# Graph network's attention: value and output weights multiplied into one, and the last stage's groups run over two buffers

## The chip, the cores and the metric

One core of one Trainium2 chip runs the whole kernel. The metric is the device time of one execution in microseconds (us); a lower time is better. Engines are TensorE (PE in the profile, its weight loads PEld), VectorE (DVE), ScalarE (ACT), GpSimd (POOL) and SyncE (SP), which issues most of the transfers.

## The reference, cut to what matters

The input is a graph of 12500 nodes and 212500 edges with 64 features for each node and each edge. Four message passing layers follow one another, each as `x = layernorm(x + layer(x))`. The change is in the fourth, attention with 4 heads:

```python
def _L3_gnn_ref(x, influence, src, tgt, Wq, bq, Wk, bk, Wv, bv, Wo, bo):   # N, D, H = 12500, 64, 4
    Q, K, V = (x @ Wq + bq), (x @ Wk + bk), (x @ Wv + bv)                  # each reshaped to N, H, D
    scores = einsum('ehd,ehd->eh', Q[src], K[tgt]) / sqrt(D) * influence[src][:, None]
    ex = exp(scores - segment_max(scores, src)[src])
    attn = ex / (segment_sum(ex, src)[src] + 1e-10)
    out = segment_sum(V[tgt] * attn[:, :, None], src)
    return out.reshape(N, H * D) @ Wo + bo
x = _layernorm(x + _L3_gnn_ref(x, ...))
```

## The kernel before, in words

The kernel sorts the edges by source, then by stages computes the three first layers, with nodes in 98 tiles of 128 (`NT`), edges gathered by destination. For attention it makes tables of the products of nodes with the query and key weights (`score_tables`), loads the list of edges sorted by source (`load_src_list`), and for each bucket of 32 source nodes sums exp(score) times the neighbours' rows, not times their values: `attention` leaves in `U` one column block for each bucket, 128 partitions (4 heads of 32 nodes) by 65 numbers, of which 64 are the weighted sum of the neighbours' rows and the last is the sum of the weights. The value weights are applied behind the sum, in the last stage. Each stage is a block of its own with one program for each engine; the engines order their work by semaphores alone, and at a block's end they meet.

**The last stage, `attention_out` (from L2007).** It works in 14 groups (`NGROUPS`) of 7 tiles (`NG`), each tile being 4 buckets (`B`). All engines loop over the groups with the same body:

- VectorE, `group(i)`: adds 1e-10 to the sums of the weights (L2049), takes the reciprocal (L2051) and multiplies the group's `U` by it into `un` (L2053). Then it waits for `y_ready`, adds the bias `bo` to `y` (L2055) and the node's old row `X` (L2057), and goes through `layer_norm` (L1381 to L1398): two sums over the 64 features with the steps between, a wait for ScalarE's root, a reciprocal and the last product into `res`. The next group's division stands behind this in the same program.
- TensorE waits for the division, and then goes through the tiles in three steps with a lag of one tile between them: four flips (L2074, matrix products with the identity, which turn 128 x 65 of `un` into 65 x 128), four products with the value weights `Wv` of a head each (L2080, 65 rows with the bias in the last) into `o_ps`, and four products with the output weights `Wo` (L2086), which add the four heads up in `y_ps`. All are float32, and each such product shows as two instructions in the trace, each with a weight load. So a tile has 24 of them, and a group 168.
- ScalarE copies the flipped tile into `uT` (L2095) and the value product into `oT` (L2098), both with two buffers, and at a group's end takes the root for the norm (`norm_root`, L1404). The root needs another table of functions than the copies, so the trace has a table load on either side of it.
- SyncE stores `res` when the norm is done (L2105; the last group by L2107 and L2108). `res`, `un` and `y_ps` have one buffer each.

```python
with pe.Fori(0, NGROUPS) as i:
    pe.wait_ge(step, i * STEPS + DIV)          # the group's division
...
wait for y_ready, then v = y + bo + X; layer_norm(..., res, roots, i)   # VectorE, in words
```

**The setup, `load_shared` (from L486).** SyncE loads all weights (attention's at L605 to L608, by the helper `load`). TensorE turns `Wq` and `Wk` per head (L636), VectorE copies the turned heads (L666), TensorE multiplies the two (L640), and VectorE copies the product to `Wqk` (L668), which the score tables use. Then it copies the other turned weights (L670), and the block ends.

`wait` and `known` (L779 to L786) leave out waits on values that are known and not over zero.

## Time and profile before

| | us |
|---|---|
| runs: median of 3 | 15234.2 |
| lowest, highest | 15214.5, 15320.26 |
| the profiled execution, its own time | 15245.37 |
| its span | 15243.6 |
| TensorE busy in it | 10158.2 |
| VectorE, ScalarE, GpSimd busy | 5428.1, 2555.1, 8604.9 |

The profile is of one execution; its span goes from the first to the last instruction and lies 1.8 us below the execution's own time. Times in the rows are counted from the span's start. "Granted clock" is the share of full speed that TensorE's clock had: 1.00 is 2.4 GHz and 0.50 is 1.2 GHz, and a stretch between has had both.

### The profile page before, as it was taken

How to read it: one execution, taken by the hardware profiler on the slowest of the kernel's cores; microseconds unless marked ns; L12 is line 12 of the kernel's file. 1: busy time of each engine (PE TensorE's matmuls, PEld its weight loads, DVE VectorE, ACT ScalarE, POOL GpSimd, SP SyncE). 2: the span in 40 equal slices, each digit the busy share in tenths (PEclk: the TensorE clock that was granted, in tenths of full speed). 3: DMA queues.
4: the chain of work that ended last, by engine and by line, in shares of the span. 5: the costliest groups of instructions: out<-in, count | busy, mean ns of one | idle time of the engine just before them, and what ended most of it. 6: DMA issues, size and time to landing. Idle time of an engine off the chain costs nothing. (4 is left out here: it accounts for less than half of the span.)

```text
span 15243.6 us, 190837 instructions
## 1 busy us (share of the span) xinstructions
PE 10158.2 (67%) x47307; PEld 8409.0 (55%) x47308; DVE 5428.1 (36%) x17142; ACT 2555.1 (17%) x5759; POOL 8604.9 (56%) x9110
## 2 busy tenths in 40 slices
PE   5599999999943333343333345778785677777668
PEld 3377777777733333343333344666663477777666
DVE  3322322222243222232222233333335455555531
ACT  0022222222220000000000001111110244444432
POOL 0144444444407777746777754777771477777720
PEclk9855555555565555555555555555555677777765
DMA  0211111111101111111111111222221222222340
GB/s 7 38 37 38 38 38 38 38 38 38 35 9 25 26 26 26 26 21 26 26 26 26 26 21 38 50 50 51 50 50 32 54 52 52 52 52 52 49 21 6
DMA packets 832536, 534.94 MB, mean 35 GB/s; under 512 B 512718, under 2 KB 654332, under 8 KB 830847
## 3 DMA queue, kind: packets, MB, share of 16 engines
q0 software_dynamic: 279040, 233.47, 10.3%
q1 hardware_dynamic: 552974, 295.63, 7.3%
q8 instruction: 190, 3.11, 0.1%
q14 instruction: 332, 2.72, 0.1%
HBM read 439.75 MB, written 88.35 MB: 35 GB/s over the span
## 5 line engine op out<-in xcount | busy, mean ns | idle before, releaser
L910 POOL DMA_INDIRECT src_table<-l_row_window,l_at x1664 | 1637.4, 984 | 1927.7 <-DVE l_at L1045 1420.5
L1856 POOL DMA_INDIRECT att_got<-rows,att_idx x2064 | 1969.5, 954 | 595.7 <-issue 544.2
L1226 POOL DMA_INDIRECT l_got<-rows,l_window x1664 | 1676.6, 1008 | 504.0 <-issue 503.2
L1226 POOL DMA_INDIRECT l1a_ring<-rows,l1a_window x1664 | 1618.1, 972 | 504.1 <-issue 500.8
L1226 POOL DMA_INDIRECT l1b_ring<-rows,l1b_window x1664 | 1617.9, 972 | 504.0 <-issue 502.3
L1272 PE MATMUL l1a_total<-l1a_ring,l1a_onehot 128*128 x3520 | 807.3, 421 | 1390.4 <-DMA l1a_ring<-rows,l1a_window 1386.7
L1272 PE MATMUL l1b_total<-l1b_ring,l1b_onehot 128*128 x3520 | 807.3, 421 | 1380.8 <-DMA l1b_ring<-rows,l1b_window 1377.0
L1272 PEld LDWEIGHTS l1a_total<-l1a_ring,l1a_onehot 128*128 128x128 f32 x3520 | 767.1, 330 | 1430.5 <-issue 1430.5
L1272 PEld LDWEIGHTS l1b_total<-l1b_ring,l1b_onehot 128*128 128x128 f32 x3520 | 767.1, 330 | 1420.9 <-issue 1420.9
L972 PE MATMUL l_found_bank<-l_base,l_hot_line_f 25*128 25x16 f32 x3328 | 1005.3, 380 | 0.0
L1887 PE MATMUL att_flipped<-ident,att_got 128*97 128x128 f32 x2064 | 445.9, 353 | 692.8 <-DMA att_got<-rows,att_idx 613.4
L972 PEld LDWEIGHTS l_found_bank<-l_base,l_hot_line_f 25*128 25x128 f32 x3328 | 826.1, 306 | 75.6 <-issue 46.7
L1904 PE MATMUL att_scores<-att_turned,att_Tt 97*128 97x128 f32 x4128 | 768.5, 348 | 70.3 <-DMA att_Tt<-T 70.3
L997 PE MATMUL l_total<-l_ring,l_onehot 128*128 x3520 | 804.4, 423 | 3.4 <-DVE acc L1059 2.9
L997 PEld LDWEIGHTS l_total<-l_ring,l_onehot 128*128 128x128 f32 x3520 | 772.9, 332 | 5.5 <-issue 5.5
L1272 PEld LDWEIGHTS l_total<-l_ring,l_onehot 128*128 128x128 f32 x3520 | 768.8, 330 | 5.9 <-issue 5.9
L1272 PE MATMUL l_total<-l_ring,l_onehot 128*128 x3520 | 766.6, 412 | 3.7 <-DVE acc L1311 3.3
L1993 DVE SCALAR_TENSOR_TENSOR U<-U,att_keep,att_sums 128x65 f32 x2064 | 582.6, 282 | 519.7 <-issue 170.5
L1034 DVE TENSOR_TENSOR l_chosen<-l_found_bank,l_hot_lo 128x128 f32<-128x128 f32 x208 | 60.7, 292 | 1972.3 <-PE l_found_bank L973 1972.3
L1904 PEld LDWEIGHTS att_scores<-att_turned,att_Tt 97*128 97x128 f32 x4128 | 720.7, 262 | 72.9 <-issue 69.2
L1301 DVE TENSOR_TENSOR l1a_onehot<-dst_local,iota_row 128x1024 f32<-128x1024 f32 x220 | 269.7, 1226 | 1307.9 <-PE l1a_total L1272 1307.3
L1301 DVE TENSOR_TENSOR l1b_onehot<-dst_local,iota_row 128x1024 f32<-128x1024 f32 x220 | 269.5, 1225 | 1306.0 <-PE l1b_total L1272 1305.6
(374 smaller groups left out, 16914.0 us busy)
## 6 DMA issues: line engine op xcount, KB each, us to landing
att_Tt<-T SPq DMA_DIRECT2D x2064, 32.5 KB
ea<-l_made SPq DMA_DIRECT2D x208, 256.0 KB, 2.1
l_attr<-ea SPq DMA_DIRECT2D x208, 256.0 KB, 2.6
l_ring<-in_edge_attr_dram SPq DMA_DIRECT2D x207, 256.0 KB
att_got<-rows,att_idx POOLq DMA_INDIRECT x2064
src_table<-l_row_window,l_at POOLq DMA_INDIRECT x1664
l1a_ring<-rows,l1a_window POOLq DMA_INDIRECT x1664, 2.5
l1b_ring<-rows,l1b_window POOLq DMA_INDIRECT x1664, 2.5
```

The lines of the kernel that those rows point to most:

```text
L910: pool.indirect_dma_start(src_table, bass.IndirectOffsetOnAxis(ap=at[r % 2][:, t:t + 1], axis=0), row_window[r // HALF][:, r % HALF * J + ...
L972: pe.matmul(found_ps[:, t, :], hot_line_f[r % 2][:, t, :], base[r % 2][:, t, :], start=True, stop=False, skip_group_check=True)
L997: ins = pe.matmul(total[r % 2][:, t, :], onehot[r % 2][:, t, :], ring[:, bass.ds(where[t], 1), :].squeeze(1), start=True, stop=True)
L1034: c.inc(dve.tensor_tensor(chosen[:], found_ps, hot_lo[r % 4][:], ALU.mult))
L1226: pool.indirect_dma_start(to(r)[:, t, 0:D], None, rows, bass.IndirectOffsetOnAxis(ap=at, axis=0)).then_inc(arrived[r % GB], 16)
L1272: ins = pe.matmul(to, onehot[r % 2][:, t, :], ring[:, bass.ds(at[t], 1), :].squeeze(1), start=True, stop=True)
L1301: dve.tensor_tensor(onehot[r % 2][:], s["dst_local"][:, bass.ds(v * J, J)].unsqueeze(2).broadcast_to([P, J, P]), s["iota_row"][:].unsqueez ...
L1856: pool.indirect_dma_start(got[k][:, t, 0:D], None, rows, bass.IndirectOffsetOnAxis(ap=idx[k][:, t:t + 1], axis=0)).then_inc(gathered[k], 16)
L1887: ins = pe.transpose(flipped[r % 2][0:K, t, :], got[k][:, half * UNIT + t, :], s["ident"][:])
L1904: ins = pe.matmul(scores[r % 2][:, t, :], Tt[k][:, half * UNIT + t, :], turned[r % 2][:, t, :], start=True, stop=True)
L1993: dve.scalar_tensor_tensor(to, to, keep[r % 6][:, t:t + 1], sums[r % 2][:, t, 0:D + 1], ALU.mult, ALU.add).then_inc(added, 1)
```

## The change

The value and the output weights of a head are multiplied with each other in the setup: TensorE turns `Wv` with its bias row per head, as it does `Wq` and `Wk`, VectorE copies it, TensorE multiplies it with the head's `Wo`, and VectorE copies the four products to `Wvo` (65 rows, 4 heads, 64 columns). `Wv` and `Wo` themselves become temporary tiles of the setup.

In the last stage a tile has four flips, one copy by ScalarE, and four products with `Wvo` that add the heads up in `y_ps`. `un`, `y_ps`, `res` and the semaphore for the stores have two buffers. VectorE's program is now: divide for group 0; then for each group i, divide for i+1, wait for `y` of group i, add and normalise. TensorE waits for a group's division, for the add that read its buffer of `y` two groups back, and before each flip for ScalarE's copy of the tile two back. ScalarE takes the root of group i-1 behind the third copy of group i, and the last root behind all. The groups are written out in pairs: two ahead of the loop, two in its body, two behind it.

```diff
-    sb("Wv", [D + 1, HEADS * D])
-    sb("Wo", [D, HEADS, D])
+    sb("Wvo", [D + 1, HEADS, D])
...
-        turned = [tmp(f"turned{i}", [D, HEADS, D + 1]) for i in range(2)]
+        Wv = tmp("Wv", [D + 1, HEADS * D])
+        Wo = tmp("Wo", [D, HEADS, D])
+        turned = [tmp(f"turned{i}", [D, HEADS, D + 1]) for i in range(3)]
...
-            flip_k = [banks.enter_context(nc.psum_tensor(f"shared_flipk{i}", [D, 512], F32)) for i in range(2)]
+            flip_k = [banks.enter_context(nc.psum_tensor(f"shared_flipk{i}", [D, 512], F32)) for i in range(3)]
...
-                for w in "qkv":
-                    load(s["W" + w][0:D, :], a["L3_gnn_W" + w])
-                    load(s["W" + w][D:D + 1, :], a["L3_gnn_b" + w].unsqueeze(0))
-                load(s["Wo"][:], a["L3_gnn_Wo"].rearrange("(h d) f -> d h f", d=D))
+                for w, to in (("q", s["Wq"]), ("k", s["Wk"]), ("v", Wv)):
+                    load(to[0:D, :], a["L3_gnn_W" + w])
+                    load(to[D:D + 1, :], a["L3_gnn_b" + w].unsqueeze(0))
+                load(Wo[:], a["L3_gnn_Wo"].rearrange("(h d) f -> d h f", d=D))
...
-                for i, w in enumerate(("Wq", "Wk")):
+                for i, w in enumerate((s["Wq"], s["Wk"], Wv)):
                     for h in range(HEADS):
-                        pe.matmul(flip_k[i][:, h * 128:h * 128 + D + 1], s[w][:, h * D:(h + 1) * D], s["ident"][0:D + 1, 0:D + 1], start=True, stop=True).then_inc(transposed, 1)
-
-                pe.wait_ge(cleared, 14 + 2 * HEADS)
+                        pe.matmul(flip_k[i][:, h * 128:h * 128 + D + 1], w[:, h * D:(h + 1) * D], s["ident"][0:D + 1, 0:D + 1], start=True, stop=True).then_inc(transposed, 1)
+
+                pe.wait_ge(cleared, 14 + 3 * HEADS)
                 for h in range(HEADS):
                     pe.matmul(both[:, h, 0:D + 1], turned[0][:, h, :], turned[1][:, h, :], start=True, stop=True).then_inc(transposed, 1)
+                for h in range(HEADS):
+                    pe.matmul(flip[h][0:D + 1, P:P + D], turned[2][:, h, :], Wo[:, h, :], start=True, stop=True).then_inc(transposed, 1)
...
-                dve.wait_ge(transposed, 4 + 2 * HEADS)
-                for i in range(2):
+                dve.wait_ge(transposed, 4 + 3 * HEADS)
+                for i in range(3):
                     for h in range(HEADS):
                         c.inc(dve.tensor_copy(turned[i][:, h, :], flip_k[i][:, h * 128:h * 128 + D + 1]))
-                dve.wait_ge(transposed, 4 + 3 * HEADS)
+                dve.wait_ge(transposed, 4 + 5 * HEADS)
                 c.inc(dve.tensor_copy(s["Wqk"][:], both[:, :, 0:D + 1]))
+                for h in range(HEADS):
+                    c.inc(dve.tensor_copy(s["Wvo"][:, h, :], flip[h][0:D + 1, P:P + D]))
...
+def in_pairs(run):
+
+    def all_of(eng):
+        for i in (0, 1):
+            run(i, i, 0)
+        with eng.Fori(1, NGROUPS // 2 - 1) as n:
+            for k in (0, 1):
+                run(n * 2 + k, k, n)
+        for i in (NGROUPS - 2, NGROUPS - 1):
+            run(i, i % 2, i // 2)
+    return all_of
...
 def attention_out(nc, s, out):
 
     B = P // BY_SRC.width
@@ -2019,94 +2037,108 @@
             return ctx.enter_context(nc.semaphore(f"fin_{n}"))
 
         inv = sb("inv", [P, NG * B])
-        un = sb("un", [P, NG * B, D + 1])
+        un = [sb(f"un{k}", [P, NG * B, D + 1]) for k in range(2)]
         flipped = ps("flipped", [D + 1, B, HEADS, BY_SRC.width])
         uT = [sb(f"uT{k}", [D + 1, HEADS, B, BY_SRC.width]) for k in range(2)]
-        o_ps = ps("o", [D, HEADS, P])
-        oT = [sb(f"oT{k}", [D, HEADS, P]) for k in range(2)]
-        y_ps = ctx.enter_context(nc.psum_tensor("fin_y", [P, NG, D], F32))
+        y_ps = ps("y", [P, NG, D])
         v = sb("v", [P, NG, D])
-        res = sb("res", [P, NG, D])
+        res = [sb(f"res{k}", [P, NG, D]) for k in range(2)]
         sq = sb("sq", [P, NG, D])
         stat = sb("stat", [P, 4, NG])
+        div_step = sem("div_step")
         step = sem("step")
         flip_ready = sem("flip_ready")
         uT_ready = sem("uT_ready")
-        o_ready = sem("o_ready")
-        oT_ready = sem("oT_ready")
         y_ready = sem("y_ready")
-        stored = sem("stored")
+        stored = [sem(f"stored{k}") for k in range(2)]
         roots = Roots(ctx, nc, "fin")
         DIV = 3
-        STEPS = DIV + 2 + NORM_STEPS
+        POST = 2 + NORM_STEPS
+        LAST = NGROUPS - 1
         with nc.Block() as block:
             @block.vector
             def _(dve):
-                def group(i):
-                    c = Count(step, i * STEPS)
-                    tiles = bass.ds(i * NG, NG)
+                def divide(i, k):
+                    c = Count(div_step, i * DIV)
                     u = s["U"][:, bass.ds(i * (NG * B), NG * B), :]
+                    wait(dve, div_step, i * DIV)
                     c.inc(dve.tensor_scalar(inv[:], u[:, :, D:D + 1].squeeze(2), 1e-10, None, ALU.add))
                     c.wait(dve)
                     c.inc(dve.reciprocal(inv[:], inv[:]))
                     c.wait(dve)
-                    c.inc(dve.tensor_tensor(un[:], u, inv[:].unsqueeze(2).broadcast_to([P, NG * B, D + 1]), ALU.mult))
+                    c.inc(dve.tensor_tensor(un[k][:], u, inv[:].unsqueeze(2).broadcast_to([P, NG * B, D + 1]), ALU.mult))
+
+                def post(i, k, n):
+                    c = Count(step, i * POST)
+                    wait(dve, step, i * POST)
                     dve.wait_ge(y_ready, i + 1)
-                    c.inc(dve.tensor_tensor(v[:], y_ps[:], row(s, "L3_gnn_bo", NG), ALU.add))
+                    c.inc(dve.tensor_tensor(v[:], y_ps[k][:], row(s, "L3_gnn_bo", NG), ALU.add))
                     c.wait(dve)
-                    c.inc(dve.tensor_tensor(v[:], v[:], s["X"][:, tiles, :], ALU.add))
-                    if not isinstance(i, int):
-                        dve.wait_ge(stored, i * 16)
-                    layer_norm(dve, c, v[:], sq[:], stat, res[:], roots, i)
-                    assert c.n == STEPS
-
-                group(0)
-                with dve.Fori(1, NGROUPS) as i:
-                    group(i)
+                    c.inc(dve.tensor_tensor(v[:], v[:], s["X"][:, bass.ds(i * NG, NG), :], ALU.add))
+                    wait(dve, stored[k], n * 16)
+                    layer_norm(dve, c, v[:], sq[:], stat, res[k][:], roots, i)
+                    assert c.n == POST, c.n
+
+                def run(i, k, n):
+                    if not (known(i) and i == LAST):
+                        divide(i + 1, 1 - k)
+                    post(i, k, n)
+
+                divide(0, 0)
+                in_pairs(run)(dve)
 
             @block.tensor
             def _(pe):
-                with pe.Fori(0, NGROUPS) as i:
-                    pe.wait_ge(step, i * STEPS + DIV)
-                    for t in range(NG + 2):
-                        if t < NG:
-                            for b in range(B):
-                                ins = pe.matmul(flipped[t % 2][:, b].rearrange("k h n -> k (h n)"), un[:, t * B + b, :], s["ident"][:], start=True, stop=True)
-                            ins.then_inc(flip_ready, 1)
-                        if 1 <= t < NG + 1:
-                            n = t - 1
-                            pe.wait_ge(uT_ready, i * NG + n + 1)
-                            for h in range(HEADS):
-                                ins = pe.matmul(o_ps[n % 2][:, h, :], s["Wv"][:, h * D:(h + 1) * D], uT[n % 2][:, h].rearrange("k b n -> k (b n)"), start=True, stop=True)
-                            ins.then_inc(o_ready, 1)
-                        if t >= 2:
-                            n = t - 2
-                            pe.wait_ge(oT_ready, i * NG + n + 1)
-                            for h in range(HEADS):
-                                ins = pe.matmul(y_ps[:, n, :], oT[n % 2][:, h, :], s["Wo"][:, h, :], start=(h == 0), stop=(h == HEADS - 1))
-                    ins.then_inc(y_ready, 1)
+                def flip(i, k, t):
+                    g = i * NG + t
+                    wait(pe, uT_ready, g - 1)
+                    for b in range(B):
+                        ins = pe.matmul(flipped[t % 2][:, b].rearrange("k h n -> k (h n)"), un[k][:, t * B + b, :], s["ident"][:], start=True, stop=True)
+                    ins.then_inc(flip_ready, 1)
+
+                def project(i, k, t):
+                    pe.wait_ge(uT_ready, i * NG + t + 1)
+                    for h in range(HEADS):
+                        ins = pe.matmul(y_ps[k][:, t, :], uT[t % 2][:, h].rearrange("k b n -> k (b n)"), s["Wvo"][:, h, :], start=(h == 0), stop=(h == HEADS - 1))
+                    return ins
+
+                def run(i, k, n):
+                    pe.wait_ge(div_step, i * DIV + DIV)
+                    if not (known(i) and i < 2):
+                        pe.wait_ge(step, (i - 2) * POST + 1)
+                    for t in range(NG):
+                        flip(i, k, t)
+                        if t:
+                            project(i, k, t - 1)
+                    project(i, k, NG - 1).then_inc(y_ready, 1)
+
+                in_pairs(run)(pe)
 
             @block.scalar
             def _(act):
-                with act.Fori(0, NGROUPS) as i:
-                    for t in range(NG + 1):
-                        if t < NG:
-                            act.wait_ge(flip_ready, i * NG + t + 1)
-                            act.activation(uT[t % 2][:].rearrange("k h b n -> k b h n"), flipped[t % 2][:], ACT.Copy).then_inc(uT_ready, 1)
-                        if t >= 1:
-                            act.wait_ge(o_ready, i * NG + t)
-                            act.activation(oT[(t - 1) % 2][:], o_ps[(t - 1) % 2][:], ACT.Copy).then_inc(oT_ready, 1)
-                    norm_root(act, s, stat, roots, i)
+                def run(i, k, n):
+                    for t in range(NG):
+                        act.wait_ge(flip_ready, i * NG + t + 1)
+                        act.activation(uT[t % 2][:].rearrange("k h b n -> k b h n"), flipped[t % 2][:], ACT.Copy).then_inc(uT_ready, 1)
+                        if t == 2 and not (known(i) and i == 0):
+                            norm_root(act, s, stat, roots, i - 1)
+
+                in_pairs(run)(act)
+                norm_root(act, s, stat, roots, LAST)
 
             @block.sync
             def _(sp):
-                with sp.Fori(0, NGROUPS - 1) as i:
-                    sp.wait_ge(step, i * STEPS + STEPS)
-                    sp.dma_start(out[0:(NT - NG) * P, :].rearrange("(t p) f -> p t f", p=P)[:, bass.ds(i * NG, NG), :], res[:]).then_inc(stored, 16)
-                sp.wait_ge(step, NGROUPS * STEPS)
-                sp.dma_start(out[(NT - NG) * P:(NT - 1) * P, :].rearrange("(t p) f -> p t f", p=P), res[:, 0:NG - 1, :]).then_inc(stored, 16)
-                sp.dma_start(out[(NT - 1) * P:N, :], res[0:last, NG - 1, :]).then_inc(stored, 16)
-                sp.wait_ge(stored, (NGROUPS + 1) * 16)
+                def store(i, k, n):
+                    sp.wait_ge(step, i * POST + POST)
+                    if known(i) and i == LAST:
+                        sp.dma_start(out[(NT - NG) * P:(NT - 1) * P, :].rearrange("(t p) f -> p t f", p=P), res[k][:, 0:NG - 1, :]).then_inc(stored[k], 16)
+                        sp.dma_start(out[(NT - 1) * P:N, :], res[k][0:last, NG - 1, :]).then_inc(stored[k], 16)
+                    else:
+                        sp.dma_start(out[0:(NT - NG) * P, :].rearrange("(t p) f -> p t f", p=P)[:, bass.ds(i * NG, NG), :], res[k][:]).then_inc(stored[k], 16)
+
+                in_pairs(store)(sp)
+                sp.wait_ge(stored[0], NGROUPS // 2 * 16)
+                sp.wait_ge(stored[1], NGROUPS // 2 * 16 + 16)
 
 
 def gnn(nc, a, out):
```

## Rows read from the trace of the kernel before

**Rows 1.** The page: TensorE's granted clock in 40 slices, chain that ended last.
```profile
PEclk9855555555565555555555555555555677777765
...
PE fin_flipped L2074 1%; PE fin_o L2080 1%; PE fin_y L2086 1%; DVE fin_un L2053 0%; DVE fin_v L1390 0%; DVE fin_v L2057 0%; DVE fin_v L2055 0%; DVE fin_sq L1392 0%; DVE fin_stat L1394 0%; DVE fin_stat L1386 0%; DVE fin_inv L2051 0%; ACT fin_stat L1404 0%; DVE fin_stat L1396 0%; DVE fin_inv L2049 0%; DVE fin_stat L1388 0%
```

**Rows 2.** Busy time by stretch (us): whole stage, bursts, openings, pause, other stages, tail.
```profile
core 0: us, PE busy (x) PEld busy (x) DVE busy (x) ACT busy (x) POOL busy (x), PEclk, DMA share, GB/s
14689.88:15243.60 553.72, 436.03 (x2352) 381.45 (x2352) 101.12 (x168) 155.98 (x238) 0.00 (x0) 0.63 0.03 6
...
14692.57:14715.75 23.18, 23.16 (x168) 20.31 (x168) 0.00 (x0) 9.56 (x15) 0.00 (x0) 0.91 0.01 2
15117.11:15139.71 22.60, 22.58 (x168) 19.88 (x168) 0.00 (x0) 9.56 (x15) 0.00 (x0) 0.94 0.00 0
14816.76:14856.32 39.56, 39.55 (x168) 34.49 (x168) 0.00 (x0) 9.56 (x15) 0.00 (x0) 0.50 0.00 0
...
14692.57:14696.50 3.93, 3.93 (x18) 3.60 (x19) 0.00 (x0) 0.81 (x2) 0.00 (x0) 0.50 0.01 2
...
14715.80:14723.80 8.00, 0.00 (x0) 0.00 (x0) 7.18 (x12) 1.58 (x2) 0.00 (x0) 0.58 0.14 29
...
1500.00:4000.00 2500.00, 2494.81 (x10829) 1868.29 (x10829) 734.02 (x2628) 553.30 (x877) 1159.27 (x1188) 0.50 0.15 38
11915.40:11921.68 6.28, 6.28 (x16) 2.03 (x16) 3.46 (x6) 0.00 (x0) 0.00 (x0) 1.00 0.02 7
15235.22:15243.60 8.38, 0.00 (x0) 0.00 (x0) 4.74 (x9) 0.30 (x1) 0.00 (x0) 0.50 0.13 26
```

**Rows 3.** Timeline behind the first group: start, us, instructions [idle before <-releaser].
```profile
14715.77 0.62 DVE L2055 TENSOR_TENSOR fin_v<-fin_y,rows 128x448 f32<-128x448 f32 x1 [23.26 <-PE fin_y L2086]
...
14719.92 0.30 ACT L1404 ACTIVATE fin_stat<-fin_stat,ln_eps 128x7 f32<-128x7 f32 x1 [4.19 <-DVE fin_stat L1394]
...
14720.33 1.28 ACT L2095 ACT_TABLE_LOAD   x1
...
14721.71 2.05 DVE L2053 TENSOR_TENSOR fin_un<-U,fin_inv 128x1820 f32<-128x1820 f32 x1
...
14723.82 3.65 PE L2074 MATMUL fin_flipped<-ident,fin_un 128*65 128x128 f32 x16 [8.09 <-DVE fin_un L2053]
```

**Rows 4.** Timeline of TensorE and ScalarE within the first group, full clock.
```profile
14700.45 1.09 PE L2074 MATMUL fin_flipped<-ident,fin_un 128*65 128x128 f32 x8
...
14701.47 1.09 PE L2080 MATMUL fin_o<-fin_uT,Wv 65*64 65x128 f32 x8
14701.57 0.59 ACT L2095 ACTIVATE fin_uT<-fin_flipped 65x512 f32<-65x512 f32 x1 [1.46 <-PE fin_flipped L2074]
...
14702.48 1.10 PE L2086 MATMUL fin_y<-Wo,fin_oT 64*128 64x64 f32 x8
...
14703.51 1.09 PE L2074 MATMUL fin_flipped<-ident,fin_un 128*65 128x128 f32 x8
```

**Rows 5.** The same in the fifth group, half clock.
```profile
14833.66 1.97 PE L2074 MATMUL fin_flipped<-ident,fin_un 128*65 128x128 f32 x8
...
14835.56 1.97 PE L2080 MATMUL fin_o<-fin_uT,Wv 65*64 65x128 f32 x8
...
14837.45 1.97 PE L2086 MATMUL fin_y<-Wo,fin_oT 64*128 64x64 f32 x8
...
14839.35 1.97 PE L2074 MATMUL fin_flipped<-ident,fin_un 128*65 128x128 f32 x8
```

**Rows 6.** Timeline of the setup's products for attention.
```profile
587.34 1.13 PE L636 MATMUL shared_flipk<-ident,Wq 65*64 65x65 f32 x8
...
588.26 1.07 PE L636 MATMUL shared_flipk<-ident,Wk 65*64 65x65 f32 x8
589.37 1.14 DVE L666 COPY shared_turned<-shared_flipk 64x65 f32<-64x65 f32 x8 [55.66 <-PE shared_flipk L636]
...
590.57 1.14 PE L640 MATMUL shared_both<-shared_turned 64*65 64x65 f32 x8 [1.23 <-DVE shared_turned L666]
```

## The prediction

> **What bounds the kernel now.** I read the page first, for the weight of each part: the clock row shows TensorE at 5 or 6 tenths of full speed in the first three quarters of the span and at 7 in most of attention [rows 1]. The chain that ended last lies wholly in attention's last stage, so all that the change does there counts in the time, but only there: what is before the stage is bounded by other things and is not touched, apart from a few setup instructions. Then the busy times by stretch, for the size of the stage. It runs from 14689.88 us to the end at 15243.6, 553.72 us, and TensorE is busy for 436.03 of them at a mean clock of 0.63 [rows 2]. VectorE has 101 us of work in it and ScalarE 156, so TensorE's work, and the pauses of TensorE between groups, are the bound.
>
> The order of time shows a group. VectorE divides, TensorE works on seven tiles, then VectorE adds and normalises while TensorE stands: the add starts at 14715.77, TensorE's next flips start at 14723.82, and the row of these flips gives 8.09 us of idle time, released by VectorE's `fin_un` [rows 3]. In this pause lie, one after another, the add, five norm steps, ScalarE's root, two more VectorE steps and the three of the next division. So a group is a burst of TensorE and a pause of 8.0 us.
>
> The bursts come in two lengths. One is 23.18 or 22.60 us, at a mean clock of 0.91 or 0.94; the other is 39.56 us at 0.50 throughout [rows 2]. Seven long ones are 276.9 us, and the remaining 159.1 us of the 436.03 are seven short ones of 22.7 us, so half of the 14 groups run at 2.4 GHz and half at 1.2. Two things about the clock are to be seen. A short burst opens at 0.50, in the flips, and goes over to 1.00 after 3.93 us; in the pause behind it the clock goes down again (0.58 over the pause) [rows 2]. A long burst is fully busy for 39.56 us and never rises: being busy is not enough.
>
> Inside a burst the pace is set by TensorE at either clock. At full clock four flips (8 instructions) start at 14700.45, the value product at 14701.47, the output product at 14702.48 and the next flips at 14703.51: 1.02, 1.01 and 1.03 us [rows 4]. At half clock the same steps are 1.90, 1.89 and 1.90 us [rows 5]. ScalarE's copy is 0.59 us and fits beside a step.
>
> **The change, part by part.**
>
> (1) The value product (98 tiles, 4 heads, two passes each: 784 instructions) and its 98 copies by ScalarE go. What stays per tile is the flips and one product of the 65 turned rows with the joint weights. This product is not in the trace; it loads 128 columns and streams 64, as the output product does, with 65 rows in place of 64. I take the output product's 1.03 us at full clock and 1.90 at half. The bounds are 0.9 and 1.1 at full clock: nothing excludes a small loss from the 65th row, but the value product has 65 rows and is no dearer than the others (1.01), so 1.03 is the nearest. A group is thus 7 x (1.02 + 1.03) = 14.35 us at full clock and 7 x (1.90 + 1.90) = 26.6 us at half, 12.25 us apart.
>
> (2) The pauses go. VectorE now divides for group i+1 before it normalises group i, `un`, `y` and `res` have two buffers, so that TensorE finds its input ready. What VectorE has to do between two groups, 8.0 us with the root in it [rows 3], is shorter than a group of TensorE at either clock, so it hides. TensorE's new waits (for the division, for the add two groups back, for the copy of the tile two back) all look at things that are at least a step old. Behind each of them stand flips, and ScalarE waits for those; none should be late.
>
> (3) The root moves. ScalarE now takes it in the midst of the next group, behind the third copy, and queued behind it are copies four to seven. Counting from the start P of a group's last product at full clock: the flips of the next group's first three tiles start at P+1.0, 2.05 and 4.1, the third copy ends near P+5.8, VectorE's variance is ready at about P+5.3 (1.1 us to the add, then 4.15 us from 14715.77 to ScalarE's start at 14719.92 [rows 3]). So the root's wait is already over. But the two table loads, 1.28 us each, and the root's 0.30 now stand before copy four, which ends at about P+9.4 where TensorE wants it at P+9.2. I charge 0.25 us a group, 13 x 0.25 = 3.3 us, at full clock, and nothing at half, where a step is longer. Bounds are 0 and 2.9 us a group, the whole of the three instructions.
>
> (4) What does not shrink: the first division, 14689.88 to 14692.57, is 2.7 us, and from the last add's start to the end of the span it is 8.4 us [rows 2]. The second division, added before the first norm, is VectorE's alone, 2.6 us beside TensorE's first group. The stores are as many and as large; they get a buffer each, so a store has two groups in which to land.
>
> (5) Setup. Four more turns of Wv, four copies, four products and four copies stand in the chain from TensorE to VectorE and back. A set of four of the first kind is 0.92 us from start to end of the steady stream, four copies 0.57 (half of 1.14), four products 0.95, and four copies again 0.57 [rows 6]: 3.0 us. Bounds 0 (if the next block's work were late for another reason, and the trace shows no such reason) and 4.2 (the full spans of each, unoverlapped). I take 3.0.
>
> **The clock decides the size.** The new stage has no pause in which the clock could fall, and its lowest mix, two products between flips, has more flips in it than the steady mix that held 1.00 in the short bursts (one step of three) [rows 4]. A stretch with 65-row products alone, in the stage that makes the score tables, ran its 6.28 us at 1.00 too [rows 2]. So once risen, it should stay. Does it rise? In the old stage it rose only within or just behind the opening flips of a group, in 7 of 14 groups. The new one keeps these opening flips of two tiles in each of its 14 groups, and if a group misses, the next comes at another moment. With a chance of about one half each, the first, second or third group gets it. I allow 1.6 us for the opening at half clock (18 matmul instructions took 3.93 us [rows 2], at full clock they take 2.3) and 6.1 us, half a group's difference, for a missed rise.
>
> A rule of the Trainium skill bears on this, page "TensorE: Matmul & The Clock Gate", Part 1, section "What's actually happening": the throttled clock is the default and activity releases it. By it the continuous stage would run at full clock from its first group, 6.1 us better than my sum. The trace agrees only in part: the fall in each pause fits, but the fully busy long bursts at 0.50 speak against.
>
> **Sum.** 2.7 + 14 x 14.35 + 3.3 + 1.6 + 6.1 + 8.4 = 223.0 us in place of 553.7: 330.7 less. With 3.0 for the setup the profiled execution's 15245.4 us becomes 14917.7. It stands 11.2 us above the median of the runs shown, 15234.2, so I forecast 14906.5 us, 2.15% faster.
>
> **Rivals.**
>
> A, the forecast: the clock rises in one of the first groups and stays. Its own range is 14885 to 14935.
>
> B, the clock rises and falls as it does now, half of the groups at each level, for instance because TensorE waits for short times on ScalarE. 2.7 + 7 x 14.35 + 7 x 26.6 + 3 + 8.4 = 300.8, saving 252.9 us: 14984 us. For it: seven of fourteen is what the stage does now. Against: each fall seen had a pause behind the burst.
>
> C, the clock never rises: 2.7 + 14 x 26.6 + 8.4 = 383.5, saving 170.2 us: 15067 us, 1.1% faster. For it: in the edge stage TensorE was busy for 2494.81 of 2500 us and the clock was 0.50 for all of them [rows 2], so a dense mix can stay at half for good; and now no long pause resets anything. Against: that stretch has no opening flips such as these, and such flips brought the rise in half of the cases.
>
> D, slower than before: the overlap fails at VectorE, since the norm of a group now waits for the store of its own buffer and the division of the next group stands behind that norm. At half clock and wholly in series a group would be 26.6 + 8.0 = 34.6 us, and from a wait of over 3.9 us a group on it would decide (554 - 11 - 3 = 540, by 14 is 38.5). With 6 us of waiting it is 14 x 40.6 + 11 = 579 us, or 15263 us. Against: the last stores are issued behind the norm's last step and all is over within the 8.38 us tail of which the norm takes over 5 [rows 2, 3], so a store lands in about 3 us, and two buffers hide it.
>
> E, the change doesn't do what it says: the groups don't overlap (some wait orders them as before), only the value product is gone. 2.7 + 7 x 14.35 + 7 x 26.6 + 7 x 1.6 + 13 x 8.0 + 8.4 = 413 us, saving 141: 15096 us, 0.9% faster. The edit's waits read against it.
>
> **How the numbers follow.** A 0.60, B 0.15, C 0.17, E 0.05, D 0.03. About 1%, 152 us, is what a measurement of this kernel can tell from no change, as its runs lie up to 106 us apart; the bound is at 15082 us. A and B are beyond it, C lies at it and I give 0.10 of its 0.17 to faster and the rest to the same, E is within it, D is slower (within 1% by its own price, but its wait has no upper end). That makes 0.85, 0.12 and 0.03. The range goes from 14880 (A with no missed rise, no stall and a free setup, and 10 us of scatter) to 15085 (C with its scatter).
>
> **What would show it.** Right: the stage is some 223 us long; TensorE's idle time before the first flips of a group is gone from VectorE's `fin_un`; eight instructions start each 1.0 us; the clock is 1.00 from the first or second group to the end; ScalarE's two table loads stand between the third and fourth copy, and TensorE waits there by 0.3 us at most; the setup is 3 us longer. Wrong: a clock of 0.50 through the stage (C, about 383 us), alternating levels (B), pauses of several us at each group (D, E), or a product of the new shape that takes clearly more than 1.03 us.

## The result, and the profile after

| | before | after |
|---|---|---|
| median of the runs, us | 15272.0 (4 runs, 15214.5 to 15320.26) | 14854.33 (4 runs, 14851.77 to 14863.01) |
| the profiled execution, us | 15245.37 | 14863.01 |
| its last stage, us | 553.7 | 183.55 |
| start of the last stage, us | 14689.88 | 14677.55 |

The ratio of the times is 0.9729, with a 95% interval of 0.9687 to 0.9771: 2.7% faster. The forecast was 14906.5 us, a gain of 2.15%. Its direction holds, but the measured median lies below the lower end of the range, 14880. In the profiled executions 382.4 us went, of which 370.2 lie in the last stage (330.7 were forecast) and 12.3 ahead of it.

The page of the changed kernel, its span and clock row, to be held against [rows 1]: the last slice holds the whole stage now and stands at 7 tenths with the end of attention in it.

```profile
span 14861.1 us, 189035 instructions
...
PEclk9855555555565555555555555555555577777777
```

The stage by stretches, columns as in [rows 2]:

```profile
core 0: us, PE busy (x) PEld busy (x) DVE busy (x) ACT busy (x) POOL busy (x), PEclk, DMA share, GB/s
14677.55:14861.10 183.55, 172.35 (x1568) 171.56 (x1568) 101.52 (x168) 63.51 (x113) 0.00 (x0) 0.96 0.07 18
...
14680.26:14683.40 3.14, 3.14 (x15) 3.14 (x16) 2.54 (x3) 0.59 (x1) 0.00 (x0) 0.51 0.02 5
14684.00:14852.60 168.60, 168.60 (x1549) 167.82 (x1548) 91.66 (x153) 62.35 (x111) 0.00 (x0) 1.00 0.07 18
```

TensorE is busy for 172.35 of 183.55 us, where it was 436.03 of 553.72. It opens at half clock in the first flips, as before, but then has 1.00 for 168.60 us and is busy for all of them. There is no pause, and the clock does not fall again before TensorE's last product.

The timeline of the first two groups, to be held against [rows 3 and 4]:

```profile
14686.09 1.04 PE L2096 MATMUL fin_flipped<-ident,fin_un 128*65 128x128 f32 x8
...
14686.97 1.00 PE L2102 MATMUL fin_y<-Wvo,fin_uT 65*128 65x64 f32 x8
14687.17 0.59 ACT L2122 ACTIVATE fin_uT<-fin_flipped 65x512 f32<-65x512 f32 x1 [1.12 <-PE fin_flipped L2096]
...
14687.81 1.04 PE L2096 MATMUL fin_flipped<-ident,fin_un 128*65 128x128 f32 x8
...
14692.12 1.95 PE L2102 MATMUL fin_y<-Wvo,fin_uT 65*128 65x64 f32 x16
...
14693.91 1.91 PE L2096 MATMUL fin_flipped<-ident,fin_un 128*65 128x128 f32 x16
14694.11 0.62 DVE L2075 TENSOR_TENSOR fin_v<-fin_y,rows 128x448 f32<-128x448 f32 x1 [11.23 <-PE fin_y L2102]
...
14698.26 1.28 ACT L1409 ACT_TABLE_LOAD   x1
...
14706.10 1.91 PE L2096 MATMUL fin_flipped<-ident,fin_un 128*65 128x128 f32 x16
...
14706.38 0.62 DVE L2075 TENSOR_TENSOR fin_v<-fin_y,rows 128x448 f32<-128x448 f32 x1 [3.09 <-PE fin_y L2102]
```

From one set of flips to the next it is 14687.81 - 14686.09 = 1.72 us, for two steps of eight instructions, 0.107 us each. In [rows 4] each step alone was 1.02 or 1.03. A group's first flips start at 14693.91 and the next's at 14706.10, which is 12.19 us where the forecast had 14.35. The add for group 0 starts at 14694.11 while TensorE is in group 1: the overlap does what it says. ScalarE's load of the root's table at 14698.26 is the only one in the stage (28 before). And the setup, against [rows 6]:

```profile
590.77 1.07 PE L637 MATMUL shared_flipk<-ident,shared_Wv 65*64 65x65 f32 x8
591.88 1.67 DVE L669 COPY shared_turned<-shared_flipk 64x65 f32<-64x65 f32 x12 [56.82 <-PE shared_flipk L637]
...
594.54 1.08 PE L643 MATMUL shared_flip<-shared_Wo,shared_turned 64*65 64x64 f32 x8
...
596.00 0.60 DVE L673 COPY Wvo<-shared_flip 65x64 f32<-65x64 f32 x4
```

Turning `Wv` adds four products behind those of `Wk`, the copies of turned heads take 1.67 us in place of 1.14, and the second product set and the four copies to `Wvo` follow. VectorE's first step of the next block, the conversion of `pair_bucket`, starts 9.55 us behind TensorE's first instruction of this block (588.45 to 598.00), where it was 6.77 (586.81 to 593.58): 2.8 us, against 3.0 forecast.

### The profile page after: what moved, and what is told of

The parts are those of the page before. It is cut to its first block and busy times, and to the rows that moved or that the text cites. A ratio compares the mean times of both kernels' runs of the same rounds, so it can differ in the third digit from the quotient of the medians.

```text
span 14861.1 us, 189035 instructions
## 1 busy us (share of the span) xinstructions
PE 9876.4 (66%) x46539; PEld 8180.0 (55%) x46540; DVE 5418.7 (36%) x17150; ACT 2460.8 (17%) x5634; POOL 8589.7 (58%) x9110
```

## The experiments

All stage lengths below are from the first division in the last stage to the end of the span. The first four experiments ran on one chip, one run each, beside one run of the kernel before (15226.84 us). The other four ran on a second chip, beside seven runs of the kernel before (median 15231.69 us). Runs of the kernel before differ by up to 0.7% in their whole time, so the stage's length is what is compared. Where `...` stands within a line of code, the line is shortened.

**Merged product, groups in series.** The two buffers and the written-out groups stay.

```diff
                 def run(i, k, n):
+                    post(i, k, n)
                     if not (known(i) and i == LAST):
                         divide(i + 1, 1 - k)
-                    post(i, k, n)
...
-                        if t == 2 and not (known(i) and i == 0):
-                            norm_root(act, s, stat, roots, i - 1)
+                    norm_root(act, s, stat, roots, i)
...
-                norm_root(act, s, stat, roots, LAST)
```

> The changed kernel with its groups in series again: VectorE divides for the next group only behind the norm, and ScalarE takes the root at the group's own end. Theory 1 (the pauses make the clock fall, so the overlap is worth more than the pauses themselves): a pause of about 8 us comes back behind each group, the clock falls to 0.50 in each, and each burst opens at 0.50; if about half of the bursts stay at 0.50 the last stage is 340 to 380 us (183.5 in the changed kernel). Theory 2 (the clock would hold in any case because the product with joint weights is denser): the stage is 183.5 + 13 x 8.0 = 288 us, at 1.00 in the bursts.

The stage by windows, and TensorE's waits in it (us in total, times, longest):

```profile
14629.65:15022.70 393.05, 273.72 (x1568) 271.44 (x1568) 101.08 (x168) 63.61 (x113) 0.00 (x0) 0.60 0.03 8
```

```profile
PE fin_flipped L2096 <- DVE fin_un L2069: 112.9, 14, 8.4
```

15024.77 us, beside 15226.84 for the kernel before. The stage is 393.05 us at a mean clock of 0.60. The 13 pauses of 8.0 to 8.4 us are back (with the wait for the first division they make the 112.9 us), and with them the half clock: eight bursts of 23.5 us stay at 0.50, and six of about 14.2 us rise. Theory 2, a clock that would hold in any case, is out: it gave 288. Theory 1's range ended at 380, a little too low. The merge alone takes 553.72 - 393.05 = 160.7 us off the stage.

**Overlapped groups, products apart.** The setup is that of the kernel before. The counters of ScalarE's two copies of a tile are joined to one. The edit is shown against the changed kernel.

```diff
-                    for t in range(NG):
-                        flip(i, k, t)
-                        if t:
-                            project(i, k, t - 1)
-                    project(i, k, NG - 1).then_inc(y_ready, 1)
+                    for t in range(NG + 2):
+                        if t < NG:
+                            flip(i, k, t)
+                        if 1 <= t < NG + 1:
+                            value(i, t - 1)
+                        if t >= 2:
+                            ins = project(i, k, t - 2)
+                    ins.then_inc(y_ready, 1)
```

Here `value` makes the products with `Wv` into `o_ps`, and `project` those with `Wo` into `y_ps`.

> The kernel before with the groups overlapped by two buffers, but with value and output products apart. Theory 1 (without pauses the clock holds): 1.00 from the first or second group to the end, a step of four products about 1.02 us, a group 21.5 us, the stage 305 to 320 us. Rival (the lighter mix of products lets the clock fall or never rise): bursts of 39.6 us, the stage up to 565 us. Theory 3 (a gap of 0.17 us ahead of each value and output product comes from the changed shape of the weights in the array): these gaps stay at 1.02 us a step. Theory 4 (it comes from the pause structure or ScalarE's waits): the step goes to 0.86 us as in the changed kernel and the stage to 265 us.

The stage and one stretch in it by windows, then TensorE's timeline around that stretch:

```profile
14616.05:14933.70 317.65, 306.43 (x2352) 268.92 (x2352) 101.53 (x168) 119.93 (x211) 0.00 (x0) 0.95 0.04 11
14662.90:14666.30 3.40, 3.40 (x17) 3.07 (x17) 3.22 (x6) 0.68 (x2) 0.00 (x0) 0.51 0.00 0
```

```profile
14657.73 1.09 PE L2097 MATMUL fin_o<-fin_uT,Wv 65*64 65x128 f32 x8
14658.75 1.10 PE L2103 MATMUL fin_y<-Wo,fin_oT 64*128 64x64 f32 x8
14659.78 1.09 PE L2097 MATMUL fin_o<-fin_uT,Wv 65*64 65x128 f32 x8
14660.80 2.00 PE L2103 MATMUL fin_y<-Wo,fin_oT 64*128 64x64 f32 x16
14662.73 3.45 PE L2091 MATMUL fin_flipped<-ident,fin_un 128*65 128x128 f32 x16
14666.10 1.22 PE L2097 MATMUL fin_o<-fin_uT,Wv 65*64 65x128 f32 x8
```

14935.44 us, and 317.65 us of stage, 236.1 less than before and within theory 1's 305 to 320. The steps stay at 1.02 us, so the gap comes neither from the pauses nor from a shortage of buffers: theory 4 is out. But theory 1 is wrong on one point. The clock falls here though TensorE never stops. At a group's end five steps follow one another without a flip (value, output, value and twice output, from 14657.73 to 14662.73). Behind them the clock is 0.50, and it is 1.00 again at 14666.4, when the next group's two sets of flips have run. There are five such dips of 3.4 us in the stage, each at a group's end; eight of the 13 ends between groups pass without one. A pause is not needed for a fall.

**The joint product over 64 rows.**

```diff
-ins = pe.matmul(y_ps[k][:, t, :], uT[t % 2][:, h]..., s["Wvo"][:, h, :], ...)
+ins = pe.matmul(y_ps[k][:, t, :], uT[t % 2][0:D, h]..., s["Wvo"][0:D, h, :], ...)
```

> The changed kernel with the joint product over 64 rows in place of 65; it leaves out the bias row. 
The kernel leaves out the row with the value bias, so its run serves for the time alone.

```profile
14625.00:14835.20 210.20, 198.94 (x1568) 178.69 (x1568) 101.51 (x168) 62.33 (x113) 0.00 (x0) 0.97 0.06 16
```

```profile
14704.98 1.09 PE L2096 MATMUL fin_flipped<-ident,fin_un 128*65 128x128 f32 x8
14706.00 1.10 PE L2102 MATMUL fin_y<-Wvo,fin_uT 64*128 64x64 f32 x8
14707.03 1.09 PE L2096 MATMUL fin_flipped<-ident,fin_un 128*65 128x128 f32 x8
```

**The kernel before, padded.** The value product has 65 columns, the output product 65 rows.

```diff
-    sb("Wv", [D + 1, HEADS * D])
-    sb("Wo", [D, HEADS, D])
+    sb("Wv", [D + 1, HEADS * D + 1])
+    sb("Wo", [D + 1, HEADS, D])
...
+                c.inc(dve.memset(s["Wv"][:], 0.0))
+                c.inc(dve.memset(s["Wo"][:], 0.0))
...
-        o_ps = ps("o", [D, HEADS, P])
-        oT = [sb(f"oT{k}", [D, HEADS, P]) for k in range(2)]
+        o_ps = ps("o", [D + 1, HEADS, P])
+        oT = [sb(f"oT{k}", [D + 1, HEADS, P]) for k in range(2)]
...
-ins = pe.matmul(o_ps[n % 2][:, h, :], s["Wv"][:, h * D:(h + 1) * D], ...)
+ins = pe.matmul(o_ps[n % 2][:, h, :], s["Wv"][:, h * D:(h + 1) * D + 1], ...)
```

> The kernel before with the value product widened to 65 columns and the output product to 65 rows (the added row of the output weights is zero). Theory 3: the gaps of 0.17 us (0.33 at half clock) ahead of both products go, a step is 0.86 us at full and 1.57 at half clock, and with half of the groups at each level the stage is some 49 us shorter than 553.7. Theory 4: steps stay at 1.02 and 1.90 us. The number of groups at half clock may differ by chance, so the steps decide, not the total.

```profile
14628.65:15036.50 407.85, 290.13 (x2352) 288.21 (x2352) 101.06 (x168) 156.42 (x238) 0.00 (x0) 0.79 0.04 8
```

```profile
14704.17 1.04 PE L2076 MATMUL fin_flipped<-ident,fin_un 128*65 128x128 f32 x8
14705.04 1.04 PE L2082 MATMUL fin_o<-fin_uT,Wv 65*65 65x128 f32 x8
14705.92 1.00 PE L2088 MATMUL fin_y<-Wo,fin_oT 65*128 65x64 f32 x8
14706.76 1.04 PE L2082 MATMUL fin_o<-fin_uT,Wv 65*65 65x128 f32 x8
14707.64 1.95 PE L2088 MATMUL fin_y<-Wo,fin_oT 65*128 65x64 f32 x16
...
14717.79 3.68 PE L2076 MATMUL fin_flipped<-ident,fin_un 128*65 128x128 f32 x16 [8.21 <-DVE fin_un L2055]
```

Again the stage, and TensorE's timeline in a short burst with the next group's flips. The steps are 0.87, 0.88 and 0.84 us, with the same work and one column or row more in each. So the columns count too: the value product's weights had 65 rows before as well, and only their 64 columns were not over 64, yet the gap between flips and value product is gone. Both products went from 64 to 65, and TensorE got faster. The surprise is the stage, 407.85 us in place of 553.7, 145.9 less. The expectation's estimate for the steps alone was 49 us. The rest comes with the clock: it rises in all 14 bursts, not in 7, and its mean is 0.79. The pauses are there still (8.21 us idle). Why the padded bursts all rise is not shown. The whole time is 15038.23 us, 1.2% below the one run of the kernel before beside it.

**Flips as transposes.**

```diff
-ins = pe.matmul(flipped[t % 2][:, b]..., un[k][:, t * B + b, :], s["ident"][:], start=True, stop=True)
+ins = pe.transpose(flipped[t % 2][:, b]..., un[k][:, t * B + b, :], s["ident"][:])
```

> The changed kernel with its flips made by TensorE's transpose in place of the float32 product with the identity, so one instruction for each flip in place of two. Theory A (TensorE's instructions at 0.107 us each are the bound at full clock): a tile takes 12 x 0.107 = 1.29 us in place of 1.72, the stage some 183.5 - 98 x 0.43 = 141 us. Rival (transposes are what the clock takes as idleness, or the lighter flips let it fall): the clock is 0.50 for part or all of the stage, a tile takes about 2.4 us there, the stage up to 245 us, and the change is no gain.

```profile
14638.05:14894.30 256.25, 244.98 (x1176) 241.62 (x1176) 101.57 (x168) 62.27 (x113) 0.00 (x0) 0.50 0.05 13
```

```profile
14769.20 1.06 PE L2096 MATMUL fin_flipped<-ident,fin_un 128*65 128x128 f32 x4
14770.06 1.80 PE L2102 MATMUL fin_y<-Wvo,fin_uT 65*128 65x64 f32 x8
14771.66 1.06 PE L2096 MATMUL fin_flipped<-ident,fin_un 128*65 128x128 f32 x4
```

The rival holds. The clock is 0.50 for the whole stage, through 244.98 us of busy TensorE, and a tile takes 2.46 us (14769.20 to 14771.66) with 12 instructions where it took 1.72 with 16. A quarter fewer instructions made the stage 256.25 us, 72 us longer than the 184.45 of the changed kernel on the same chip. The ratio to the kernel before is 0.9768 (0.9737 to 0.9799), beside 0.9720 (0.9689 to 0.9751) without this edit. The run does not tell whether it is the transposes themselves that hold the clock down, or that fewer full products are left.

**Overlapped groups, products apart and padded.** The second experiment's stage with the fourth's padding.

> The kernel before with the groups overlapped by two buffers and both products padded to 65 columns and 65 rows, value and output products still apart. If the gaps at each change of the weights' shape were what let the clock fall in the busy stage of the run with the overlap alone: 1.00 from the first group to the end, a tile at 3 x 0.86 = 2.59 us, the stage 254 + 11 = 265 us. If it was the share of flips (a third in place of a half): the clock still falls at the ends of groups, with the stage at 275 us or more.

```profile
14643.05:14926.10 283.05, 271.75 (x2352) 271.16 (x2352) 101.56 (x168) 120.12 (x211) 0.00 (x0) 0.92 0.05 12
```

```profile
14680.34 1.04 PE L2099 MATMUL fin_o<-fin_uT,Wv 65*65 65x128 f32 x8
14681.22 1.00 PE L2105 MATMUL fin_y<-Wo,fin_oT 65*128 65x64 f32 x8
14682.06 1.04 PE L2099 MATMUL fin_o<-fin_uT,Wv 65*65 65x128 f32 x8
14682.93 1.96 PE L2105 MATMUL fin_y<-Wo,fin_oT 65*128 65x64 f32 x16
14684.72 3.58 PE L2093 MATMUL fin_flipped<-ident,fin_un 128*65 128x128 f32 x16
14688.10 1.07 PE L2099 MATMUL fin_o<-fin_uT,Wv 65*65 65x128 f32 x8
```

283.05 us, not 265. The steps are at the quick pace (14682.06 to 14682.93), but the clock falls at 14684.8, behind the same five steps without a flip, and rises at 14688.2, when the flips are through. There are again five such dips, all at ends of groups; three of them last 6.8 us, past the two sets of flips. So the gaps were not needed for the falls of the second experiment, and the second reading of the expectation, that the flips count, fits better. What the changed kernel has at that place, two products and then two sets of flips, held 1.00 in every group. No run changes the number of steps without flips alone, so this cause is argued and not shown.

**Both kernels once more.**

> The kernel before, unchanged, for a second look. If the scatter of its times comes from how many of the 14 groups find the full clock, the last stage differs from 553.7 us by a multiple of 16.9 us; if it comes from the stages ahead, the last stage's start differs from 14689.9 us and the stage is as before.

> The changed kernel, unchanged, beside the others on one chip. The stage is again 183.5 us within 3, as no group misses the full clock; a missed first group would add up to 10 us. The ratio to the kernel before lies within 0.969 to 0.977.

The last stage of the kernel before, and of the changed one, in these runs:

```profile
14634.45:15187.80 553.35, 435.52 (x2352) 381.10 (x2352) 101.14 (x168) 156.01 (x238) 0.00 (x0) 0.63 0.03 6
```

```profile
14643.45:14827.90 184.45, 173.16 (x1568) 172.37 (x1568) 101.57 (x168) 63.51 (x113) 0.00 (x0) 0.96 0.07 18
```

The kernel before has 553.35 us (553.72 in the first run) but its stage starts at 14634.45 and not at 14689.88. Again seven of its 14 bursts rise. So the difference between these two runs, 15189.52 and 15245.37 us, comes from the stages ahead and not from a count of groups at full clock. The changed kernel's stage is 184.45 us (183.55), starting at 14643.45 (14677.55), and its ratio of 0.9720 lies within the expected 0.969 to 0.977.

## Why the prediction was right or wrong

**The bound and the structure: right.** The last stage was the place, all its pauses went, VectorE's and ScalarE's work hides beside TensorE, and what stays at the start and, from the last add on, at the end is 2.7 and 8.4 us as forecast.

**The clock: the forecast held, for a reason that I had only in part.** It rose in the first group and stayed (A). The argument from the pauses was too simple: the clock also falls in a fully busy TensorE, behind the five steps without flips at a group's end (second and sixth experiments). The argument from the mix, that the new stage never has more than two products between flips, is the one that these runs leave standing. That such a stage can stay at half clock for all its length, as rival C had it, is real: with transposes in place of full flips the clock never rose. The allowance of 6.1 us for a missed group was not needed: the clock rose in the first group in both runs of the changed kernel, and in all three experiments that overlap the groups and keep the full flips, where I had given each group about one half. The Trainium skill, page "TensorE: Matmul & The Clock Gate", Part 4, says that transposes don't count as work of TensorE in the way of other products, and that the full clock doesn't engage for them. The transposes' run agrees, with 0.50 throughout.

**The step that failed: the price of a product, part (1).** I took 1.03 us for the joint product and 1.02 for the flips from [rows 4], and gave 0.9 as the lower bound. They measured 1.72 together. Of the 1.02 us of each old step 0.16 was no work of that step, but came with the change to or from weights with 64 columns or 64 rows (third and fourth experiments). The trace of the kernel before had it. Its weight loads in the last stage waited, for nothing that the profile shows ("issue"), before 84 of the 98 sets of value products and 84 of the 98 of output products:

```profile
PEld fin_o L2080 <- issue: 21.2, 84, 0.3
PEld fin_y L2086 <- issue: 21.1, 84, 0.3
```

In the timeline each such wait is 0.17 us at full clock and 0.33 at half. I had counted them as part of the step. The joint product has the bias row in it and 128 columns, so both dimensions are over 64, as in the flips, and no such wait is left. This is 14 x (14.35 - 12.19) = 30.2 us of the 39.5 by which the stage was off, and it alone takes the forecast from 14906.5 to 14876.3 us, below the range.

The Trainium skill, page "TensorE: Matmul & The Clock Gate", Part 3 ("What overlaps and what doesn't"), has weight loads overlap with running products only where they lie in other rows of the array. The changed kernel's trace differs: all its weights start at row 0 and have 65 or 128 rows, and the loads are busy for 171.56 us beside products that are busy for 172.35, at 0.107 us for each pair. In this stage such waits came only in the kernels whose weights have a side of 64.

**The root, part (3): mis-sized.** 3.3 us were charged for two table loads in each group; there is one load in the stage. Once ScalarE had the root's table, its copies went on with it, so the copies need no table of their own. In the loop before, both were loaded in each group. The place of the root is not the reason: with the root at a group's end (first experiment) there is one load too. TensorE did not wait for ScalarE once. That was partly luck: the third copy and the load of one table let copy four end at 14700.33 and the product behind it start at 14700.88, and a second load of 1.28 us would have ended the copy about 0.7 us too late, by my estimate from these rows.

**The setup, part (5): right**, 2.8 us for 3.0. (Its upper bound of 4.2 is not the sum of the spans in [rows 6], which is 1.13 + 0.57 + 1.14 + 0.57 = 3.4.) But what comes behind took it up: the changed kernel is 4.7 us later at the first weight load of `l_equal` in the edge stage and only 0.9 at the last. That the last stage starts 12.3 us earlier lies within the scatter of these stages: the two profiled runs of the kernel before differ there by 55 us. I have no cause for it beyond that.

**The sum.** 30.2 for the steps, 6.1 for the missed group and 3.3 for the root make 39.6 of the stage's 39.5. With 15.3 us ahead of the stage (12.3 and the 3.0 of the setup), the profiled execution is 54.7 us below the 14917.7 forecast for it.

**What each part was worth.** The merge alone took 160.7 us off the stage, the overlap alone 236.1, both together 370.2, some 27 less than the sum. The merge does three things at once: a third of TensorE's work goes, the steps that stay get 0.16 us shorter, and no more than two products stand between flips. How much of the 160.7 us is due to each is not shown.

## What to carry to other kernels

Where small float32 products of different shapes alternate, look at the idle time of the weight loads between them. If it is there at the changes and scales with the clock, pad rows and columns to more than 64 and look again; here it was worth 0.16 us per change and, with the clock that rose in more bursts, much more. A burst of TensorE that is fully busy can still run at half clock, as the bursts of 39.56 us at 0.50 in [rows 2] did. So before making its work lighter, as with transposes, compare the granted clock of both versions and not the count of instructions.

## What was not expected of the hardware

- Weights of 64 rows or columns next to weights with both over 64 cost 0.16 us per change at full clock (1.02 in place of 0.86 us for eight instructions); 65 in place of 64 removes it.
- With the padding alone the clock rose in 14 of 14 bursts in place of 7, at unchanged pauses (one run): the stage went from 553.7 to 407.85 us.
- The clock fell to 0.50 in a TensorE without a pause, behind five steps without flips, and rose behind the next two sets of flips (at 14663.0 and 14666.4 in the second experiment).
- Flips as transposes held TensorE at 0.50 for 245 us of uninterrupted work.
